# A transformer layer with two experts per token: when the second layer of each token tile runs, where its output is scaled, and what travels with a token's row

## The chip, the cores and the metric

The kernel runs on one core of one Trainium2 chip. The time is device microseconds of one execution, median of three runs. Engines are named as in the profile: PE is TensorE's matmul side and PEld its weight loads, DVE is VectorE, ACT is ScalarE, POOL is GpSimd, SP is SyncE. A small q behind a name (PEldq, DVEq) is that engine's sequencer: register work, loads of a register from memory, waits.

## The reference, cut to what matters

```python
x = layernorm(x + attention(x))                      # 4 x 512 tokens, D = 128, 16 heads
# experts: 8 experts of 128 -> 512 -> 128, two kept for each token
z      = (x - mean) * rsqrt(var + 1e-6)
logits = (z * router_scale + router_bias) @ router_w.T + router_b
gates  = softmax(logits), the two largest, divided by their sum
y_e    = gelu((z * scale_e + bias_e) @ W1_e.T + b1_e) @ W2_e.T + b2_e
x      = layernorm(x + sum over the two kept experts of gate * y_e)
```

All of it is in float32.  The first norm has epsilon 1e-5; the experts' norm of its result has 1e-6, and both are affine functions of the same row before the norm, with two different reciprocal deviations.

## The kernel before

The work has a prologue (weight products), 64 attention steps, a loop over 39 tiles of 128 token rows, and a final norm.

**Attention.** A step k handles one head of one batch element (16 heads, 4 elements). PE computes the row scores of step k+1 (`row_scores`, line 1145), VectorE takes their row maxima (`row_maxima`, L781), GpSimd builds a diagonal of shifts from the maxima and from the column `c_s` (`spread_shift`, L490 to L496), and PE computes the transposed scores and adds the shifts (`scores`, L1129 to L1131 and L1170). The table `MID` says at which step the later pieces of a batch element run: "V" is the reciprocal deviation of the experts' norm on GpSimd, "F" that of the first norm, "Z" the normed rows `z` on ScalarE, "X" the first norm itself, in place in `xs`, on ScalarE (`first_norm`, L685).

**Rows on the way.** A token's row of `z`, with two columns behind its 128 values (where the expert's result goes, and the gate), is sent by GpSimd to two slots in memory (`send_rows`, L535), one per kept expert. Slots of one expert lie together. SyncE fetches slots back in tiles of 128 rows (`fetch_tile`, L386) into 16 buffers `z_in`. Tiles 0 to 7 need only the first two batch elements, 8 to 15 the third too. Tiles 16 to 38 need the last element, its 8 sends, and the last table of tiles ("count", "experts", "slots" on VectorE, L950 to L979).

**Tile loop.** In iteration k the engines do, each in this order:

- PE: first layer of tile k+1 (three matmuls, L1129 to L1131), second layer of tile k-1 (`second_layer`, L1360, four source matmuls, eight in the profile), the register load of the expert number of tile k+2 (L1348), the transpose of tile k+3 (L1296), the transpose of the hidden rows of tile k (L1370).
- ScalarE: the high part of the transposed tile k+3 (L674), gelu of tile k (L738), the gate times the output row of tile k-1 (`scale_y`, L678).
- VectorE: bias onto the hidden rows of tile k+1 (L1061), the low part of the transposed tile k+3 (L1010), bias onto the output of tile k-1 out of PSUM (`add_last_bias`, L1067), the register load of an expert number (L1056).
- GpSimd: `send_y` (L541), which sends the output rows of a tile to the tokens' places.

Semaphores tie them: the second layer of tile k-1 waits for its gelu, a transpose of a tile waits for the low part of the tile before (one PSUM bank), and so on. The rest of the last batch element (its attention output, norm, router, gates, slots) is laid in between by the tables `TILE_PE`, `TILE_ACT`, `TILE_DVE` and `TILE_POOL`, whose keys are the iteration and the place in it.

**End.** When all outputs are sent, they are loaded again (`load_y`), and VectorE adds the first norm and the two expert rows (L1118, L1119), takes moments (L855), and GpSimd and ScalarE finish the last norm, one batch element after another.

## Time and profile before

| what | value |
|---|---|
| median of three runs | 471.49 us (471.32 to 472.07) |
| the profiled execution, its own time | 471.28 us |
| its span, first to last instruction | 469.3 us |
| PE busy / PEld busy | 417.6 us (89%) / 336.9 us (72%) |
| DVE / ACT / POOL busy | 299.6 us (64%) / 224.5 us (48%) / 275.1 us (59%) |
| mean granted TensorE clock | 0.972 of full |

Around the span lie 471.28 - 469.3 = 2.0 us. Of the span, PE's share in the chain of work that ended last is 69%, DVE's 11%, waits on issue 7%, POOL's 6%. The granted clock is full until the last matmuls have gone; it is half where PE is idle at the end, and costs nothing there. PE's busy time counts a matmul until its modelled end, so small gaps between matmuls show better as idle time of PEld.

### The profile page before, as it was taken

Reading aid. Unit: us, or ns where it says so; the run is one execution under the profiler, and the core shown is the slowest. Engines: PE = TensorE matmul, PEld = TensorE weight load, DVE = VectorE, ACT = ScalarE, POOL = GpSimd, SP = SyncE. Lnnn points to the kernel's source line nnn. Section 1 sums busy time; section 2 is a strip of 40 time slices with the busy share of each in tenths; the row PEclk is TensorE's granted clock in tenths of the full one; section 3 lists DMA queues with packets and bytes.
Section 4 is the critical chain, followed back from the end, with each engine's and each line's share of the span. In section 5 each row is a group of like instructions: output and inputs, shape, how many; then the busy total and the mean of one; then the engine's idle time right before and its main releaser. Section 6 shows DMA issues by size and latency. Waiting matters only on the chain.

```text
span 469.3 us, 9380 instructions
## 1 busy us (share of the span) xinstructions
PE 417.6 (89%) x2814; PEld 336.9 (72%) x2814; DVE 299.6 (64%) x1056; ACT 224.5 (48%) x402; POOL 275.1 (59%) x540
## 2 busy tenths in 40 slices
PE   4899998989999899999999999998998999999400
PEld 3687877768787687887777878767676677777300
DVE  7785768667677655756986557794588444444163
ACT  2364544646365554464454446553454454444214
POOL 4199467574774777676579757478137743333322
PEclk9999999999999999999999999999999999999855
DMA  8900444474900000000000130102201231100052
GB/s 271 312 1 1 160 163 167 155 276 135 243 3 0 14 13 18 7 1 1 1 18 16 59 92 1 47 13 73 59 18 47 86 82 47 45 24 24 28 180 88
DMA packets 30591, 35.10 MB, mean 75 GB/s; under 512 B 3008, under 2 KB 20704, under 8 KB 30544
## 3 DMA queue, kind: packets, MB, share of 16 engines
q1 hardware_dynamic: 26640, 27.73, 18.8%
q0 software_dynamic: 2272, 4.69, 2.8%
q10 hardware_dynamic: 1632, 2.10, 1.4%
q8 instruction: 24, 0.39, 0.4%
q14 instruction: 23, 0.19, 0.1%
HBM read 18.64 MB, written 15.87 MB: 74 GB/s over the span
## 4 chain that ended last, share of the span: by engine, by line
PE 69%; DVE 11%; issue 7%; POOL 6%; DMA 3%; ACT 2%; DVEq 1%; POOLq 0%; SPq 0%; ACTq 0%
PE ps_sT L1360 7%; PE ps_o L1183 7%; PE ps_sT L1170 7%; PE ps_sT L1130 6%; PE ps_sT L1131 6%; PE ps_sT L1129 6%; PE ps_rows L1145 6%; PE ps_t L1129 3%; PE ps_t L1131 2%; PE ps_t L1130 2%; PE ps_rows L1129 2%; PE ps_rows L1131 2%; PE ps_t L1296 2%; PE ps_rows L1130 2%; DVE row_scratch L781 2%
## 5 line engine op out<-in xcount | busy, mean ns | idle before, releaser
L781 DVE CUSTOM_DVE_ANT_0 row_scratch<-ps_rows,causal_row 128x256 bf16<-128x256 f32 (+3 forms) x256 | 110.2, 486 | 54.9 <-PE ps_rows L1145 54.5
L625 ACT ACTIVATE p<-ps_sT,p_bias 128x512 f32<-128x512 f32 x64 | 44.0, 687 | 107.5 <-PE ps_sT L1170 107.4
L478 POOL TENSOR_SCALAR_AFFINE_SELECT p<-p 128x256 f32<-128x256 f32 x128 | 50.8, 421 | 55.3 <-ACT p L626 55.0
L1130 PE MATMUL ps_sT<-t_lo,xt_hi 128*128 128x512 f32 (+3 forms) x256 | 82.4, 322 | 0.0
L1131 PE MATMUL ps_sT<-t_hi,xt_lo 128*128 128x512 f32 (+3 forms) x256 | 82.3, 322 | 0.0
L1129 PE MATMUL ps_sT<-t_hi,xt_hi 128*128 128x512 f32 (+3 forms) x256 | 81.4, 318 | 0.3 <-ACT p L625 0.2
L1170 PE MATMUL ps_sT<-diag,onesr 128*128 128x512 f32 (+1 forms) x192 | 72.1, 375 | 3.6 <-POOL diag L496 3.6
L541 POOL DMA_INDIRECT expert_rows<-y_s,z_in x39 | 37.5, 960 | 60.4 <-ACT y_s L678 58.2
L495 POOL TENSOR_TENSOR diag<-ident,shift 128x512 fp32r<-128x512 f32 x64 | 67.1, 1048 | 5.0
L772 DVE SCALAR_TENSOR_TENSOR t_lo<-ps_t,t_bias,t_hi 128x512 fp32r<-128x512 f32 x64 | 47.8, 747 | 31.0 <-ACT t_hi L619 31.0
L619 ACT ACTIVATE t_hi<-ps_t,t_bias 128x512 fp32r<-128x512 f32 x64 | 44.0, 688 | 38.5 <-PE ps_t L1131 38.4
L626 ACT ACTIVATE p<-ps_sT,p_bias 128x768 f32<-128x768 f32 x64 | 57.2, 894 | 0.0
L1130 PEld LDWEIGHTS ps_sT<-t_lo,xt_hi 128*128 128x128 f32 x256 | 48.2, 188 | 7.1
L1129 PEld LDWEIGHTS ps_sT<-t_hi,xt_hi 128*128 128x128 f32 x256 | 48.4, 189 | 4.5 <-issue 0.6
L1360 PEld LDWEIGHTS ps_sT<-w_s,hT 128*128 128x128 f32 x312 | 38.0, 191 | 17.7 <-issue 17.7
L1131 PEld LDWEIGHTS ps_sT<-t_hi,xt_lo 128*128 128x128 f32 x256 | 48.4, 189 | 2.9
L1145 PE MATMUL ps_rows<-xt_hi,t_hi 128*128 128x512 f32 (+3 forms) x256 | 47.9, 309 | 1.7 <-DVE row_max L781 1.7
L1360 PE MATMUL ps_sT<-w_s,hT 128*128 x312 | 44.0, 284 | 3.7 <-ACT hT L738 1.5
L1145 PEld LDWEIGHTS ps_rows<-xt_hi,t_hi 128*128 128x128 f32 x256 | 42.5, 188 | 5.1 <-ACT t_hi L619 2.2
L1170 PEld LDWEIGHTS ps_sT<-diag,onesr 128*128 128x128 f32 x192 | 36.4, 189 | 8.3 <-POOL diag L496 5.3
L1061 DVE TENSOR_TENSOR h_pre<-ps_rows,b_b 128x512 f32<-128x512 f32 x39 | 26.9, 691 | 21.9 <-PE ps_rows L1131 19.8
L1183 PE MATMUL ps_o<-p,v_all 128*32 128x128 f32 (+3 forms) x512 | 37.8, 436 | 0.0
(248 smaller groups left out, 719.2 us busy)
## 6 DMA issues: line engine op xcount, KB each, us to landing
slots<-z_lo SPq DMA_DIRECT2D x8, 1040.0 KB
z_in<-slots SPq DMA_DIRECT2D x39, 65.0 KB, 1.9
w_raw<-in_w1T SPq DMA_DIRECT2D x8, 256.0 KB, 2.8
w_rows<-in_w SPq DMA_DIRECT2D x8, 256.0 KB, 3.0
w_s<-in_w2T SPq DMA_DIRECT2D x8, 256.0 KB, 5.4
b_b<-hidden_biases SPq DMA_DIRECT2D x4, 512.0 KB, 3.8
slots<-z_hi SPq DMA_DIRECT2D x8, 195.0 KB
wkT<-in_wkT SPq DMA_DIRECT2D x4, 258.0 KB, 6.6
```

Of the source, the lines that this page charges most:

```text
L478: ins = pool.affine_select(out=view, in_=view, compare_op=ALU.is_ge, fill=0.0, base=0, pattern=[[0, 2], [1, P]], channel_multiplier=-1)
L495: pool.tensor_tensor(diag[q][:, 0:JT, :], ident_b, shift[:, q, :].unsqueeze(2).to_broadcast([P, JT, P]), ALU.mult)
L626: act.activation(p32[:, g % NP, N:SC], sT[:, N:SC], ACT.Exp, bias=p_bias[:], scale=float(D) ** -0.5).then_inc(s_exp, 1)
L772: dve.scalar_tensor_tensor(t_s[1][:, g % TB, :], ps_t[:], t_bias[:, head_of(g):head_of(g) + 1], t_s[0][:, g % TB, :].bitcast(f32), op0=ALU ...
L781: ins = dve.tensor_tensor_reduce(row_scratch[:, bk, at:at + n], ps_rows[:, bk, at:at + n], causal_row[:, N - n:N], 1.0, 2 * MASKED, ALU.ad ...
L1129: pe.matmul(dst, lhs[0], rhs[0], start=start, stop=False)
L1130: pe.matmul(dst, lhs[0], rhs[1], start=False, stop=False)
L1131: return pe.matmul(dst, lhs[1], rhs[0], start=False, stop=stop)
L1145: ins = pe.matmul(ps_rows[:, bk, at:at + (j + 1) * P], t_s[0][:, g % TB, j * P:(j + 1) * P], xt[0][:, b * N:b * N + (j + 1) * P], start=(a ...
L1170: ins = pe.matmul(sT[:, T_AT[m]:T_AT[m] + n], onesr[:], tiles[:, m * P:m * P + n], start=False, stop=True)
L1183: ins = pe.matmul(ps_o[a * VS:(a + 1) * VS, m * P:N], v_all[:, head_of(g), b * JT + m, :], p32[:, g % NP, T_AT[m]:T_AT[m] + w], start=(m = ...
L1360: ins = pe.matmul(y_bank[k % 2][:, 0:D], hT[:, k % 2, c * P:(c + 1) * P], w2_s[:, bass.ds(e, 1), c, :].rearrange("p a d -> p (a d)"), star ...
```

## The change

Four things are done.

1. The second layer runs two tiles behind (in iteration k that of tile k-2), with three buffers for gelu's result instead of two.
2. The output row is put together in another way. A third column travels with each row of `z`, the ratio of the two deviations, by which `z` becomes the first norm of that row. ScalarE scales the tile's `z` rows by it ahead of gelu (`scale_x`), VectorE adds gate times bias (`add_last_bias`), and then gate times the second layer's result out of PSUM (`gate_y`). The column holds the ratio in one of a token's two rows and zero in the other, so that the sum of its two output rows holds the first norm once. The first norm over `xs` (ScalarE, "X" and four operations in the tile loop) and the final addition of `xs` are gone. GpSimd's `first_rstd` becomes `norm_ratio` (one more small operation, no offset), which writes into `z` and therefore waits until the rows of the element before have been sent. There are 12 instead of 8 buffers for outputs.
3. The prologue's copies of the values on VectorE are split: the shift columns stay ahead, the copies go behind the first maxima and `save_t_lo(1)`.
4. Pieces of the last batch element move: on PE transposing `sa` from behind the second layer of iteration 1 to its end, and the projection to iteration 2 behind the first layer; on ScalarE the copy between the two behind gelu of iteration 1; on VectorE the three table pieces from iterations 7, 8, 9 to 8, 9, 10. GpSimd computes the last element's deviations ahead of the first `send_y`, and sends its rows behind the third `send_y` instead of the fifth.

```diff
-ZW = D + 2
-NZ, NY = 16, 8
+ZW = D + 3
+NZ, NY = 16, 12
...
-        hT = sb("hT", [P, 2, HID], f32)
+        hT = sb("hT", [P, 3, HID], f32)
...
-                    (5, "h"): ["R5"], (6, "h"): ["R6"], (7, "h"): ["count"], (8, "h"): ["experts"], (9, "h"): ["slots"]}
-        TILE_POOL = {0: ["V"], 4: list(range(2 * JT)), 10: ["F"]}
-        X1_AT = 14
+                    (5, "h"): ["R5"], (6, "h"): ["R6"], (8, "h"): ["count"], (9, "h"): ["experts"], (10, "h"): ["slots"]}
+        SENDS_AT = 2
...
-            def first_rstd(b):
+            def norm_ratio(b):
+
                 pool.wait_ge(s_rstd_z[b], 1)
-                if b == LATE:
-                    pool.tensor_scalar(neg_mean[:, b, :], mv[:, b, :, 0], -1.0, None, ALU.mult)
-                link(pool.tensor_scalar(var_eps[:, b, :], mv[:, b, :, 1], 1.0, EPS_LN, ALU.mult, ALU.add))
-                link(pool.tensor_tensor(rstd[:, b, :], var_eps[:, b, :], neg_half[:], ALU.pow))
-                pool.tensor_tensor(offset[:, b, :], neg_mean[:, b, :], rstd[:, b, :], ALU.mult).then_inc(s_sums, 1)
+                if b == 0:
+                    pool.wait_ge(s_cleared, 32 * E)
+                else:
+                    pool.wait_ge(s_sent[b - 1][0], 16 * JT)
+                pool.tensor_tensor(std_z[:], var_eps[:, b, :], rstd_z[:, b, :], ALU.mult)
+                link(pool.tensor_scalar(var_x[:], mv[:, b, :, 1], 1.0, EPS_LN, ALU.mult, ALU.add))
+                link(pool.tensor_tensor(rstd_x[:], var_x[:], neg_half[:], ALU.pow))
+                link(pool.tensor_tensor(z[0][:, :, D + 2], rstd_x[:], std_z[:], ALU.mult))
...
-            def scale_y(k):
-                act.wait_ge(s_yb, k + 1)
-                act.activation(y_s[:, k % NY, :], y_s[:, k % NY, :], ACT.Identity, bias=zero[:], scale=z_in[:, k % NZ, D + 1:D + 2]).then_inc(s_ys, 1)
+            def scale_x(k):
+                if k >= NY:
+                    act.wait_ge(s_yout[k % NY], 16 * (k // NY))
+                act.activation(y_s[:, k % NY, :], z_in[:, k % NZ, 0:D], ACT.Identity, bias=zero[:], scale=z_in[:, k % NZ, D + 2:D + 3]).then_inc(s_xr, 1)
...
             save_t_lo(0)
+            shifts_of_two_tiles(1, banks[V_BANKS[1]])
+            row_maxima(0)
+            save_t_lo(1)
             for i in range(2):
                 values_of_two_tiles(i, banks[V_BANKS[i]])
-            row_maxima(0)
-            save_t_lo(1)
...
             def add_last_bias(k, e):
+                dve.wait_ge(s_xr, k + 1)
+                dve.scalar_tensor_tensor(y_s[:, k % NY, :], e_rows[:, bass.ds(e, 1), :].rearrange("p a d -> p (a d)"), z_in[:, k % NZ, D + 1:D + 2],
+                                         y_s[:, k % NY, :], op0=ALU.mult, op1=ALU.add).then_inc(s_yb, 1)
+
+            def gate_y(k):
                 dve.wait_ge(s_y, k + 1)
-                if k >= NY:
-                    dve.wait_ge(s_yout[k % NY], 16 * (k // NY))
-                dve.tensor_tensor(y_s[:, k % NY, :], y_bank[k % 2][:, 0:D], e_rows[:, bass.ds(e, 1), :].rearrange("p a d -> p (a d)"), ALU.add).then_inc(s_yb, 1)
+                dve.wait_ge(s_yb, k + 1)
+                dve.scalar_tensor_tensor(y_s[:, k % NY, :], y_bank[k % 2][:, 0:D], z_in[:, k % NZ, D + 1:D + 2], y_s[:, k % NY, :],
+                                         op0=ALU.mult, op1=ALU.add).then_inc(s_ys, 1)
...
-                if k >= 1:
-                    add_last_bias(k - 1, experts[k - 1])
+                if k >= 2:
+                    gate_y(k - 2)
+                add_last_bias(k, experts[k])
...
-                link(dve.tensor_tensor(tiles, xs[:, b * JT:(b + 1) * JT, :], y_in[:, b * JT:(b + 1) * JT, 0, :], ALU.add))
-                link(dve.tensor_tensor(tiles, tiles, y_in[:, b * JT:(b + 1) * JT, 1, :], ALU.add))
+                link(dve.tensor_tensor(tiles, y_in[:, b * JT:(b + 1) * JT, 0, :], y_in[:, b * JT:(b + 1) * JT, 1, :], ALU.add))
...
-                if k >= 1:
-                    second_layer(k - 1, experts[k - 1])
-                late(k, "L2")
+                if k >= 2:
+                    second_layer(k - 2, experts[k - 2])
```

The program of TensorE in one tile iteration reads as follows before (L1131 is the last matmul of a first layer, L1360 the second layer, L1348 the expert number, L1296 a tile's transpose; a row with REGISTER_ALU or ISA is register work of the sequencer, and carries the waits):

```order
L1131 MATMUL ps_rows<-w_hi,zT_lo 128x512
L1360 REGISTER_ALU [waits y_plus_bias,gelu_ready]
L1360 MATMUL ps_sT<-w_s,hT 128x128
L1360 ISA
L1348 TENSOR_LOAD tile_ei
L1348 ISA x2
L1296 MATMUL ps_t<-ident,z_in 128x128 [waits tileT_lo_ready,tile_here7]
```

and in the changed kernel (line numbers of that program):

```order
L1130 MATMUL ps_rows<-w_hi,zT_lo 128x512
L1359 REGISTER_ALU [waits y_ready,gelu_ready]
L1359 MATMUL ps_sT<-w_s,hT 128x128
L1359 ISA
L1347 TENSOR_LOAD tile_ei
L1347 ISA x2
L1295 MATMUL ps_t<-ident,z_in 128x128 [waits tileT_lo_ready,tile_here11]
```

The rows and their places are the same; the tile whose gelu (`gelu_ready`) and whose finished output (`y_ready` for `y_plus_bias`) the second layer waits for is one further back.

VectorE in one tile iteration, before (L1061 is the hidden bias, L1010 the low part, L1067 the output's bias, L1056 the expert number):

```order
L1061 TENSOR_TENSOR h_pre<-ps_rows,b_b 128x512
L1010 TENSOR_TENSOR zT_lo<-ps_t,zT_hi 128x128 [waits tileT_hi_ready]
L1067 ISA [waits y_sent2,y_in_bank]
L1067 TENSOR_TENSOR y_s<-ps_sT,bias_rows_of_experts 128x128
L1056 TENSOR_LOAD tile_ei
L1056 ISA x2
L1061 ISA [waits hiddenT_in_bank,hidden_in_bank]
```

and now:

```order
L1055 TENSOR_TENSOR h_pre<-ps_rows,b_b 128x512
L1003 TENSOR_TENSOR zT_lo<-ps_t,zT_hi 128x128 [waits tileT_hi_ready]
L1065 SCALAR_TENSOR_TENSOR y_s<-ps_sT,z_in,y_s 128x128 [waits x_row_plus_bias,y_in_bank]
L1059 ISA [waits x_row_scaled]
L1059 SCALAR_TENSOR_TENSOR y_s<-bias_rows_of_experts,z_in,y_s 128x128
L1050 TENSOR_LOAD tile_ei
L1050 ISA x2
L1055 ISA [waits hiddenT_in_bank,hidden_in_bank]
```

One operation of 128 by 128 is added, and the wait for ScalarE's scaled row stands ahead of the load of the next expert number and of the next hidden bias.

## Rows read from the trace of the kernel before

**Rows 1.** Busy time of each engine in the steady part of the tile loop.
```profile
core 0: us, PE busy (x) PEld busy (x) DVE busy (x) ACT busy (x) POOL busy (x), PEclk, DMA share, GB/s
371.18:430.80 59.62, 57.09 (x353) 43.52 (x353) 25.92 (x66) 29.15 (x70) 23.73 (x28) 1.00 0.17 49
```

**Rows 2.** Weight loads, 371.18 to 430.80 us: busy us, mean ns | idle before them.
```profile
L1360 PEld LDWEIGHTS ps_sT<-w_s,hT 128*128 128x128 f32 x176 | 21.4, 191 | 10.3 <-issue 10.3
L1296 PEld LDWEIGHTS ps_t<-ident,z_in 128*128 128x128 f32 x23 | 3.2, 139 | 4.9 <-issue 4.9
```

**Rows 3.** Timeline of a steady tile: start us, duration us, engine, line.
```profile
390.42 0.28 ACT L674 ACTIVATE zT_hi<-ps_t 128x128 fp32r<-128x128 f32 x1 [1.25 <-PE ps_t L1296]
390.87 0.60 ACT L738 ACTIVATE hT<-ps_rows 128x512 f32<-128x512 f32 x1 [0.17 <-PE ps_rows L1370]
391.36 0.48 ACT L678 ACTIVATE y_s<-y_s,zero,z_in 128x128 f32<-128x128 f32 x1
391.56 0.97 PEld L1360 LDWEIGHTS ps_sT<-w_s,hT 128*128 128x128 f32 x8 [0.46 <-issue]
392.71 0.14 PEld L1296 LDWEIGHTS ps_t<-ident,z_in 128*128 128x128 f32 x1 [0.18 <-issue]
```

**Rows 4.** Timeline of the weight loads of iteration 2, early in the loop.
```profile
337.37 0.19 PEld L1129 LDWEIGHTS ps_rows<-w_hi,zT_hi 128*128 128x128 f32 x1
337.95 1.09 PEld L1360 LDWEIGHTS ps_sT<-w_s,hT 128*128 128x128 f32 x8
338.96 0.14 PEld L1296 LDWEIGHTS ps_t<-ident,z_in 128*128 128x128 f32 x1
339.51 0.19 PEld L1129 LDWEIGHTS ps_rows<-w_hi,zT_hi 128*128 128x128 f32 x1
```

**Rows 5.** L1348, the expert number on PE's sequencer, in iteration 2: durations ns, start.
```profile
L1348 PEldq TENSOR_LOAD <-tile_ei x1: 307/307/307, 337.9 to 337.9; - x1
```

**Rows 6.** Timeline of the stretch with the last table of tiles.
```profile
354.08 0.69 DVE L1061 TENSOR_TENSOR h_pre<-ps_rows,b_b 128x512 f32<-128x512 f32 x1 [0.42 <-issue]
356.41 0.29 DVE L1010 TENSOR_TENSOR zT_lo<-ps_t,zT_hi 128x128 fp32r<-128x128 f32 x1
357.36 0.69 DVE L1061 TENSOR_TENSOR h_pre<-ps_rows,b_b 128x512 f32<-128x512 f32 x1 [0.47 <-issue]
359.99 0.30 PE L1296 MATMUL ps_t<-ident,z_in 128*128 128x128 f32 x1 [0.50 <-DVE zT_lo L1010]
360.50 0.69 DVE L1061 TENSOR_TENSOR h_pre<-ps_rows,b_b 128x512 f32<-128x512 f32 x1 [0.46 <-issue]
363.32 0.69 DVE L1061 TENSOR_TENSOR h_pre<-ps_rows,b_b 128x512 f32<-128x512 f32 x1 [0.31 <-issue]
```

**Rows 7.** Timeline: the last send of rows, the fetch of tile 16, its transpose.
```profile
362.92 0.96 POOL L535 DMA_INDIRECT slots<-z_hi,slot_i  x1 [0.30 <-issue]
366.21 0.34 SPq L386 DMA_DIRECT2D z_in<-slots  x1
371.18 0.14 PEld L1296 LDWEIGHTS ps_t<-ident,z_in 128*128 128x128 f32 x1 [0.25 <-issue]
```

**Rows 8.** Timeline of the last tile.
```profile
439.61 0.97 PEld L1360 LDWEIGHTS ps_sT<-w_s,hT 128*128 128x128 f32 x8 [0.97 <-issue]
440.91 0.29 DVE L1067 TENSOR_TENSOR y_s<-ps_sT,bias_rows_of_experts 128x128 f32<-128x128 f32 x1 [2.04 <-PE ps_sT L1360]
442.00 0.95 POOL L541 DMA_INDIRECT expert_rows<-y_s,z_in  x1 [0.89 <-ACT y_s L678]
```

**Rows 9.** Timeline of the final norm, first batch element.
```profile
450.04 0.69 DVE L1118 TENSOR_TENSOR x_fin<-xs,y_in 128x512 f32<-128x512 f32 x1 [8.84 <-DMA y_in<-expert_rows]
450.76 0.69 DVE L1119 TENSOR_TENSOR x_fin<-x_fin,y_in 128x512 f32<-128x512 f32 x1
```

**Rows 10.** Timeline of the prologue's end.
```profile
18.33 0.48 DVE L820 TENSOR_TENSOR v_all<-ps_sT,row_bias 128x128 f32<-128x128 f32 x2
19.32 0.41 DVE L781 CUSTOM_DVE_ANT_0 row_scratch<-ps_rows,causal_row 128x256 bf16<-128x256 f32 x1
23.13 0.19 PEld L1170 LDWEIGHTS ps_sT<-diag,onesr 128*128 128x128 f32 x1
```

More of the change, by code:

```diff
@@ L163, in post_ln_layer @@
         var_eps = sb("var_eps", [P, B, JT], f32)
-        rstd = sb("rstd", [P, B, JT], f32)
+        var_x = sb("var_x", [P, JT], f32)
+        rstd_x = sb("rstd_x", [P, JT], f32)
+        std_z = sb("std_z", [P, JT], f32)
         rstd_z = sb("rstd_z", [P, B, JT], f32)
@@ L565, in _ @@
                     elif name == "F":
-                        first_rstd(b)
+                        norm_ratio(b)
                 if k in SENDS:
@@ L576, in _ @@
             mask_probabilities(G - 1)
+            late_rstd()
+            norm_ratio(LATE)
             for k in range(NK):
                 send_y(k)
-                for name in TILE_POOL.get(k, []):
-                    if name == "V":
-                        late_rstd()
-                    elif name == "F":
-                        first_rstd(LATE)
-                    else:
-                        send_rows(LATE, name)
+                if k == SENDS_AT:
+                    for n in range(2 * JT):
+                        send_rows(LATE, n)
             for b in range(B):
@@ L710, in _ @@
                         tanh_of_margins(b)
-                    elif name == "X":
-                        for j in range(JT):
-                            first_norm(b * JT + j)
                 if k >= G - 2:
@@ L1112, in _ @@
                 late(k, "y")
-            add_last_bias(NK - 1, experts[NK - 1])
+            for k in range(NK - 2, NK):
+                gate_y(k)
             for b in range(B):
-                dve.wait_ge(s_x1, b + 1)
                 dve.wait_ge(s_yin[b], 16)
                 tiles = x_fin[:, b]
-                link(dve.tensor_tensor(tiles, xs[:, b * JT:(b + 1) * JT, :], y_in[:, b * JT:(b + 1) * JT, 0, :], ALU.add))
-                link(dve.tensor_tensor(tiles, tiles, y_in[:, b * JT:(b + 1) * JT, 1, :], ALU.add))
+                link(dve.tensor_tensor(tiles, y_in[:, b * JT:(b + 1) * JT, 0, :], y_in[:, b * JT:(b + 1) * JT, 1, :], ALU.add))
                 link(moments(b, tiles))
@@ L1412, in _ @@
                 late(k, "T")
-            second_layer(NK - 1, experts[NK - 1])
+            for k in range(NK - 2, NK):
+                second_layer(k, experts[k])
 def lay_out(i):
```

52 lines of the change are left out of this document (22 added, 30 removed).

## The prediction

> **What bounds the kernel now.** I read the page first, then the busy time per stretch, the weight loads of the tile loop, and the timeline of single tiles. PE has the largest share of the chain of waits, in attention and in the tile loop. The attention steps run without gaps on PE and the change hardly touches them; it is decided in the tile loop and after it. From the transpose of tile 16 to that of tile 38 lie 22 tiles in 59.62 us, 2.71 us each [rows 1]. PE looks 96% busy there, but its weight loads sit idle: 10.3 us ahead of the second layer and 4.9 us ahead of the tile's transpose [rows 2], 0.47 and 0.22 us a tile. The page calls both "issue". The timeline of one tile shows what they are: gelu starts at 390.87 and ends at 391.47, and the second layer's first load starts at 391.56, 0.09 us behind [rows 3]. So the second layer waits for gelu of the tile transposed just before, and the sequencer, held at that wait, is late with the expert number that precedes the next transpose. Iteration 2 shows the same 32 instructions with gelu long done: from the first layer's load at 337.37 to the next at 339.51 it takes 2.14 us, with the second layer at 337.95 and the transpose at 338.96 back to back [rows 4]. The two gaps are the difference of 0.57 us.
>
> **The change part by part.** All terms are against the profiled execution's span, 469.3 us.
>
> *Second layer two tiles behind: steady part.* In iteration k gelu of tile k-2 is a whole iteration old. PE's instructions per tile stay the same, so their own time is that of iteration 2, 2.14 us [rows 4]. What could be late next? The sequencer: in iteration 2 the load of the expert number starts at 337.9 [rows 5], when the second layer's first weights are only being loaded [rows 4], so it runs about 1 us ahead and hides the number's 0.31 us and the register work behind it. ScalarE has 0.28, 0.48 and 0.60 us per tile as before [rows 3], now with the row scaled ahead of gelu; 1.36 us of 2.14. VectorE, counted from a tile's transpose (one period before 392.71, so at 390.05): ScalarE's high part ends at 0.65, the scaled row, which starts as the high part drains, at about 1.05. Then come the bias operation, the next expert number and the hidden bias. From low part to hidden bias it takes 0.95 us when nothing is hidden (356.41 to 357.36 [rows 6]); the hidden bias takes 0.69. So the hidden bias starts near 2.0 and ends near 2.7 after the transpose, while the next low part is not due before 2.14 + 0.65 = 2.79. And a hidden bias is needed an iteration later only. I take 2.14: 22 x 2.14 = 47.1 instead of 59.6, **-12.5 us**. Bounds: 2.71 if another wait takes its place (0), 2.46 if of the 0.47 us ahead of the second layer only half goes and the gap ahead of the transpose stays (-5.5), 2.10 at best (-13.4).
>
> The Trainium skill, page "TensorE: Matmul & The Clock Gate", section "Wait — 56ns, not 53.3ns?", has a rule against this: with decoding in the sequencer's program it spends about 62 ns per matmul, which bounds short matmuls. Counted for 16 matmuls and 16 loads of a tile plus the register load it would be an estimate of about 2.5 us a tile, and the term only about -4.6. Iteration 2 did its 32 in 2.14 us in this trace, part of it from a lead; the rule is the reason why the second rival below has a chance of its own.
>
> *The stretch ahead of it.* From the late norm's transpose near 342.3 to 371.18 PE waits for VectorE, which does the router, slots and table of the last element; with a table piece an iteration of VectorE takes 3.14 us (357.36 to 360.50), and PE waits 0.50 us for the low part [rows 6]. The chain up to the late norm is one of latencies (projection, residual, moments, deviation), which the moved pieces leave where it is within 0.1 us; PE only gets there a second layer short. Behind it VectorE has one operation more per tile, about 0.1 us where the expert number is the longer path, and table pieces one iteration later. Following its hidden biases: that of 354.08 comes near 354.5, three iterations' 0.1 later. The iteration behind it has no table piece now and takes 1.3 us (0.61 to the low part, then three short operations). The three with pieces follow, 3.28, 3.14 and 2.82 us before (354.08, 357.36, 360.50, 363.32 [rows 6]) and 0.1 more each: 365.4. The low part of that turn is 1.0 us ahead of it, at 364.4, and 0.4 us behind its start PE can transpose tile 14, near 364.9. Two iterations of 2.14 later, that of tile 16 comes near 369.2; it was 371.18 [rows 7]. Its rows must be there: the last send starts at 362.92 and the fetch at 366.21 [rows 7]; the sends move by the delay of the gates' operations on VectorE, 0.3 us, and the fetch then lands about 2 us later, near 368.6. Just in time. I take 369.3: **-1.9 us**. Bounds: 371.2 (0), and 368.3, where the tile lands if its sends don't move (-2.9).
>
> *End of the loop.* The last transpose to the last send takes 11.2 us (430.8 to 442.00). Behind it PE has two first layers, five second layers and four transposes of hidden rows; in iteration 2 these pieces take 0.58, 1.01 and 0.44 us (the tile's own transpose 0.11) [rows 4]. Ahead of the hidden transposes of tile 38 stand 0.11 + 3 x 0.44 + 2 x 0.58 + 3 x 1.01 = 5.6 us; its gelu ends 0.75 + 0.60 us behind their start, at 6.95, and the second layer of 37 fills the time until 7.06. Its own second layer starts at 7.1, the output is ready for VectorE 1.3 us later (439.61 to 440.91 [rows 8]), 0.29 us of `gate_y`, and 0.28 us to the send, 8.9 in all. ScalarE's scaling, 0.48 us and a hand-over, is off this path. **-2.3 us**, between -1.5 and -3.
>
> *Final norm.* Each element loses one addition of 128 by 512 on VectorE, 450.04 to 450.76 [rows 9], 0.72 us with its link. VectorE runs from 450.04 to 461.8 without a wait but the first, so all four count unless a load or GpSimd's power (1.4 us) sets the pace, which is 2.2 us then: **-2.9 us**, between -2 and -3.
>
> *Prologue.* The value copies, twice 0.48 us and more in all from 18.33, go behind the maxima, which started at 19.32 [rows 10]; they can start 0.8 us sooner. But the first scores use the banks that the copies read, and wait for them until about 21.8; the first scores begin 0.6 before 22.37 and the shifts' product, at 23.13 [rows 10], 0.6 sooner. Steps that wait for weights by DMA do so relative to their own issue, so it stays. **-0.6 us**, between 0 and -0.8.
>
> *At nothing.* Attention without "X" (ScalarE, half idle), `norm_ratio` with one operation of 0.2 us more on GpSimd, which ends it over 1 us before its next diagonal is due; if that cover were gone, 0.3 us for each of three elements. The waits on sent rows are long over there. Queued behind the last element's `norm_ratio` is the first `send_y`, until about 343 instead of 338; nobody waits for it with 12 buffers. After the 8 row sends outputs 3 to 11 are queued, 1.26 us each against 2.14 per tile; with buffers for 12 ScalarE's next use is at least 5 us behind. Rows one word longer: nothing.
>
> Sum: -0.6 - 1.9 - 12.5 - 2.3 - 2.9 = -20.2; span 449.1, with the 2.0 us around it 451.1. The profiled execution is 0.2 us under the median, so **451.3 us**.
>
> **The rivals.**
>
> *The sequencer bounds the tile.* For it: its work is serial, two iterations in a row at full rate occur nowhere in this trace, and each expert number costs 0.31 us plus register work. Against: [rows 4, 5]. Counted at 2.46 us a tile, 7.0 us come back: 458.
>
> *The wait is replaced.* The second layer now waits for `gate_y` of two tiles before it, the transpose for VectorE's low part; if one of them ends as late as gelu did, the tile stays at 2.69. Then 12.5 us and most of the 1.9 are not there: about 465. Against: both are over an iteration old.
>
> *Slower: VectorE chains to ScalarE.* If the next transpose had to follow the whole chain of a tile (high part to 0.63, scaled row 0.48 more, bias and expert number 0.95, hidden bias 0.69, low part 0.29, hand-over 0.1), a tile would take 3.1 us instead of 2.71, from tile 5 on 34 x 0.4 = +13.6; less the final norm, the prologue and 0.7 of the end: +9.4, 481. It decides from the point where VectorE's turn in a tile exceeds PE's 2.71; for it speaks VectorE's stretch at 3.14 [rows 6], against it that its buffers give a transpose a whole tile of slack.
>
> *The change doesn't do what it says.* The late rows could hold back tile 16 by more than PE gained, so the loop starts its fast part later: 3 us later gives 454, inside the range.
>
> **How the numbers follow.** My forecast holds with chance 0.70 (447.5 to 455), the sequencer's bound 0.16, the replaced wait 0.07, slower 0.03, and 0.04 for ends that cancel near the old time. The time is the likeliest's, 451.3. The range, 447.5 to 458, leaves out 0.1 above and little below. A difference of 0.2% (0.9 us) is what a measurement of this kernel can tell from none; faster 0.94, same 0.02, slower 0.04.
>
> **What would show it.** In the changed trace: 22 tiles between the transposes of tiles 16 and 38 in 47 us; no idle time of weight loads ahead of the second layer; the transpose of tile 16 about 2.5 us before 371.2; the last send 8.9 us behind the last transpose; one addition per element at the end. A tile over 2.3 us, or idle time of weight loads without a releaser, would make the prediction wrong.

## The result, and the profile after

The changed kernel takes 450.26 us (median of 4 runs, 450.05 to 451.03) where the kernel before takes 471.78 us in the same comparison: a ratio of 0.955, 95% interval 0.953 to 0.956. The forecast was 451.3 us. The profiled execution took 450.34 us with a span of 448.6 us, 20.7 us less than before. Some rows of the page after:

```profile
span 448.6 us, 9410 instructions
PE 402.6 (90%) x2814; PEld 336.4 (75%) x2814; DVE 310.2 (69%) x1091; ACT 214.3 (48%) x386; POOL 275.7 (61%) x543
```

PE has the same number of instructions and 15 us less busy time, which is no less work: a matmul counts until its modelled end, and fewer of them end into a gap. Busy time says little here; the stretches say all. The transpose of tile 16 comes at 367.98 us, that of tile 38 at 415.06. Busy time per engine between the two, and the weight loads of that stretch (busy, mean ns, idle ahead of them):

```profile
367.98:415.06 47.08, 47.08 (x354) 44.04 (x353) 33.64 (x89) 25.19 (x66) 24.45 (x27) 1.00 0.25 68
L1359 PEld LDWEIGHTS ps_sT<-w_s,hT 128*128 128x128 f32 x177 | 23.2, 191 | 2.0
L1295 PEld LDWEIGHTS ps_t<-ident,z_in 128*128 128x128 f32 x22 | 3.2, 144 | 0.0
```

[Rows 1] had 59.62 us for these 22 tiles, now it is 47.08, 2.14 us each; [rows 2] had 10.3 and 4.9 us of idle time ahead of L1360 and L1296 (now L1359 and L1295), and it is 2.0 and 0.0. One tile of it in the timeline (start, duration, engine, line):

```profile
393.66 0.14 PEld L1295 LDWEIGHTS ps_t<-ident,z_in 128*128 128x128 f32 x1
394.26 0.48 ACT L681 ACTIVATE y_s<-z_in,zero 128x128 f32<-128x128 f32 x1
394.39 0.29 DVE L1003 TENSOR_TENSOR zT_lo<-ps_t,zT_hi 128x128 fp32r<-128x128 f32 x1
394.60 0.34 DVE L1065 SCALAR_TENSOR_TENSOR y_s<-ps_sT,z_in,y_s 128x128 f32<-128x128 f32 x1
394.64 0.59 ACT L730 ACTIVATE hT<-ps_sT 128x512 f32<-128x512 f32 x1
394.80 1.09 PEld L1359 LDWEIGHTS ps_sT<-w_s,hT 128*128 128x128 f32 x8
394.88 0.35 DVE L1059 SCALAR_TENSOR_TENSOR y_s<-bias_rows_of_experts,z_in,y_s 128x128 f32<-128x128 f32 x1
395.71 0.69 DVE L1055 TENSOR_TENSOR h_pre<-ps_rows,b_b 128x512 f32<-128x512 f32 x1 [0.48 <-PE ps_rows L1130]
395.80 0.14 PEld L1295 LDWEIGHTS ps_t<-ident,z_in 128*128 128x128 f32 x1
```

In [rows 3] the second layer's loads began 0.09 us behind the end of gelu. Here they begin at 394.80 while gelu (394.64 to 395.23) still runs: it is another tile's. VectorE waits for PE ahead of the hidden bias (0.48 us here) as it did before: 12.5 us in the 22 tiles then, 11.5 now. What has gone is its wait for ScalarE's high part, 21.4 us in the 22 tiles before and 2.5 now; the first row is of the kernel before (371.18 to 430.80 us), the second of the changed one (367.98 to 415.06 us):

```profile
L1010 DVE TENSOR_TENSOR zT_lo<-ps_t,zT_hi 128x128 fp32r<-128x128 f32 x22 | 6.4, 292 | 21.4 <-ACT zT_hi L674 21.4
L1003 DVE TENSOR_TENSOR zT_lo<-ps_t,zT_hi 128x128 fp32r<-128x128 f32 x22 | 6.4, 291 | 2.5
```

The whole way, each piece from one trace less the same piece from the other (sums of starts, us):

| piece | before | after | difference | forecast |
|---|---|---|---|---|
| start to the first row scores (L1145, now L1144) | 17.62 | 16.53 | -1.09 | 0 |
| from there to the row scores of step 5 | 23.36 | 22.92 | -0.44 | -0.6 |
| from there to the transpose of tile 0 | 279.10 | 278.59 | -0.51 | 0 |
| tile 0 to tile 16 | 51.10 | 49.94 | -1.16 | -1.9 |
| tile 16 to tile 38 | 59.58 | 47.08 | -12.50 | -12.5 |
| tile 38 to the last send | 11.24 | 9.03 | -2.21 | -2.3 |
| last send to the first final addition | 8.04 | 8.18 | +0.14 | 0 |
| final norm to the end of the span | 19.26 | 16.33 | -2.93 | -2.9 |

### The profile page after: what moved, and what is told of

Its sections match the earlier page's. It is cut to its first block, busy times and chain, and to the rows that moved or that the text cites. A ratio compares the mean times of both kernels' runs of the same rounds, so it can differ in the third digit from the quotient of the medians.

```text
span 448.6 us, 9410 instructions
## 1 busy us (share of the span) xinstructions
PE 402.6 (90%) x2814; PEld 336.4 (75%) x2814; DVE 310.2 (69%) x1091; ACT 214.3 (48%) x386; POOL 275.7 (61%) x543
## 4 chain that ended last, share of the span: by engine, by line
PE 69%; DVE 11%; POOL 7%; issue 6%; DMA 3%; ACT 2%; DVEq 1%; POOLq 0%; SPq 0%; ACTq 0%
PE ps_o L1182 8%; PE ps_sT L1169 7%; PE ps_sT L1129 7%; PE ps_sT L1130 7%; PE ps_sT L1128 6%; PE ps_rows L1144 6%; PE ps_sT L1359 6%; PE ps_t L1128 3%; PE ps_t L1129 2%; PE ps_t L1130 2%; PE ps_rows L1128 2%; DVE row_scratch L768 2%; PE ps_rows L1130 2%; PE ps_rows L1129 2%; POOL diag L495 2%
## 5 line engine op out<-in xcount | busy, mean ns | idle before, releaser
L1144 PE MATMUL ps_rows<-xt_hi,t_hi 128*128 128x512 f32 (+3 forms) x256 | 48.0, 309 | 1.1 <-DVE row_max L768 1.1
L1144 PEld LDWEIGHTS ps_rows<-xt_hi,t_hi 128*128 128x128 f32 x256 | 42.6, 188 | 4.3 <-ACT t_hi L621 1.5
L1359 PEld LDWEIGHTS ps_sT<-w_s,hT 128*128 128x128 f32 x312 | 40.4, 191 | 3.1
L1359 PE MATMUL ps_sT<-w_s,hT 128*128 x312 | 41.1, 275 | 0.0
```

The source lines that it names most:

```text
L1144: ins = pe.matmul(ps_rows[:, bk, at:at + (j + 1) * P], t_s[0][:, g % TB, j * P:(j + 1) * P], xt[0][:, b * N:b * N + (j + 1) * P], start=(a ...
L1359: ins = pe.matmul(y_bank[k % 2][:, 0:D], hT[:, k % 3, c * P:(c + 1) * P], w2_s[:, bass.ds(e, 1), c, :].rearrange("p a d -> p (a d)"), star ...
```

## The experiments

All times are medians; the kernel before had 471.1 to 471.4 us beside them. The changed kernel's 450.26 is the measure for variants of it.

**The distance alone undone.** `second_layer` and `gate_y` one tile behind, the rest as changed.

```diff
-                if k >= 2:
-                    second_layer(k - 2, experts[k - 2])
+                if k >= 1:
+                    second_layer(k - 1, experts[k - 1])
```

> The changed kernel with the second layer, and gate_y, of tile k-1 again in iteration k; all else as changed. Theory (the wait for gelu was the gap): both gaps of the weight loads come back, 0.47 and 0.22 us a tile, and gelu comes about 0.1 us later than before, since the scaled row now stands ahead of it on ScalarE: a tile of 2.7 to 2.85 us instead of 2.14, 22 of them +12.5 to +15.5, the end of the loop +1: 464 to 467 us. Rival (the gain came from the scaling leaving the path behind the output, or from the moved pieces): a tile of 2.14 to 2.2 us, 450 to 453 us.

Measured: 468.33 us, a tile 2.79 us. Weight loads of the 22 tiles, and the stretch:

```profile
369.70:431.15 61.45, 57.13 (x352) 43.51 (x353) 33.73 (x88) 25.25 (x66) 24.96 (x27) 1.00 0.19 51
L1359 PEld LDWEIGHTS ps_sT<-w_s,hT 128*128 128x128 f32 x176 | 21.4, 191 | 12.1 <-issue 12.1
L1295 PEld LDWEIGHTS ps_t<-ident,z_in 128*128 128x128 f32 x23 | 3.2, 139 | 4.8 <-issue 4.8
```

Both gaps are back, the first with 0.08 us a tile more than in [rows 2], since the scaled row stands ahead of gelu on ScalarE. Undoing two lines takes back 18 of 21.5 us: the size of a tile and the mechanism are shown. It came out 1.3 us above the expected range: the end of the loop grew by 1.6 us, 10.66 instead of 9.03, where 1 was expected, and the stretch from tile 0 to tile 16, which the sum left out, by 1.5.

**The distance alone done.** The kernel before with the second layer, output bias and scaling two tiles behind and three gelu buffers.

```diff
-                if k >= 1:
-                    second_layer(k - 1, experts[k - 1])
+                if k >= 2:
+                    second_layer(k - 2, experts[k - 2])
...
-                    scale_y(k - 1)
+                    scale_y(k - 2)
...
-                    add_last_bias(k - 1, experts[k - 1])
+                    add_last_bias(k - 2, experts[k - 2])
```

> The kernel before with only one part of the change: the second layer, the output bias and the scaling run two tiles behind, with three gelu buffers. Theory: a tile takes 2.14 us, -12.5 for the steady part; the end of the loop gains 2.2 less the scaling that stays on its path (0.8), -1.4; the stretch ahead gains 0.5 to 1; final norm and prologue as before: 471.5 - 14.7, 455.5 to 458.5 us. Rival (the two-tile distance pays only with the row put together ahead of gelu, since ScalarE's scaling and the send still hang on the second layer): a tile over 2.3 us, above 461 us.

Measured: 463.61 us. Tiles behind tile 19 take 2.14 us, as the theory says, but the time is 5.1 us above the expected range, and the rival's number fits for a reason that it doesn't name. Between the transposes of tiles 6 and 7 lie 8.98 us. GpSimd there, and what PE's weight loads did:

```profile
342.18 0.97 POOL L541 DMA_INDIRECT expert_rows<-y_s,z_in  x1 [11.62 <-ACT y_s L678]
343.19 1.05 POOL L510 TENSOR_TENSOR rstd_z<-var_eps,neg_half 128x4 f32<-128x4 f32 x1
345.51 0.42 PEld L1211 LDWEIGHTS ps_o<-ident,z_lo 128*128 128x128 f32 x4 [3.46 <-issue]
346.85 2.01 PEld L1217 LDWEIGHTS ps_o<-rw_s,saT 128*128 128x128 f32 x8
345.90:352.00 6.10, 6.10 (x28) 5.79 (x27) 3.21 (x11) 1.80 (x5) 1.03 (x1) 0.51 0.03 11
376.00:380.00 4.00, 3.53 (x15) 3.25 (x16) 1.18 (x3) 1.25 (x3) 3.21 (x6) 0.59 0.35 101
```

The last element's deviation (L510) stands behind the first send of outputs, and that send now comes an iteration later: 342.18 instead of 338.04 us. PE waits 3.46 us for the normed rows. Then TensorE runs 6.1 us at half of full speed, 1.2 GHz (the granted clock is the number behind POOL's busy time, 0.51): the router's eight loads take 2.01 us, where the eight of a second layer take 0.97 [rows 3]. The same once more at tile 16 (the last row), for whose rows PE's weight loads wait 2.16 us.

**And with GpSimd's order.** The same kernel with the deviation ahead of the first send, and the late rows behind the third send.

```diff
-        TILE_POOL = {0: ["V"], 4: list(range(2 * JT)), 10: ["F"]}
+        TILE_POOL = {2: list(range(2 * JT)), 10: ["F"]}
...
+            late_rstd()
             for k in range(NK):
                 send_y(k)
```

> The kernel before with the second layer two tiles behind, as in only_two_behind, and in addition GpSimd's order of the change: the last element's deviation ahead of the first send of outputs instead of behind it, the last element's rows behind the third send instead of the fifth. Theory (what only_two_behind lost against its forecast is the deviation queued behind a send that now comes an iteration later, 4.1 us, and the late rows, both with a fall of TensorE's clock behind the wait): transpose of tile 16 near 370 us instead of 376.5, 22 tiles of 2.14, 9.8 us to the last send, 27.4 us behind it: 455.5 to 458.5 us. Rival (TensorE's and ScalarE's pieces, which still stand in their old places, cost it): 460 to 463 us.

Measured: 457.08 us, within the theory; tile 16 at 368.82 us, 22 tiles in 48.39. Moving one instruction of 1 us and a batch of sends is worth 6.5 us between the two medians; the runs don't part the two moves, but tiles 6 and 7 lie 4.33 us apart here and 8.98 there. The 1.3 us over 47.08 lie ahead of tile 19, where ScalarE's in-order queue holds the first norm (which the change drops) in front of a high part; it waits 2.71 us there for GpSimd's offset.

**Is the third gelu buffer needed?**

```diff
-        hT = sb("hT", [P, 3, HID], f32)
+        hT = sb("hT", [P, 2, HID], f32)
...
-                wait(act, s_y, k - 2)
+                wait(act, s_y, k - 1)
```

> The changed kernel with two gelu buffers instead of three. gelu of tile k then has to wait for the second layer of tile k-2. Theory: in program order that second layer stands ahead of the hidden transposes for which gelu waits anyway (its loads end at 413.0 us, gelu starts at 413.9), so nothing changes: 450.3 us, within 0.5. Rival (the third buffer carries the gain, since the end of the second layer comes late for ScalarE): gelu 0.1 to 0.4 us later a tile; as the second layer has over a tile of slack, the cost would show only at the end and in the stretch with the table, 451 to 454 us.

Measured: 450.29 us. The third buffer makes no difference that these runs can tell: the second layer of tile k-2 has read its buffer when gelu of tile k starts, 394.30 against 395.20 us:

```profile
368.59:415.62 47.03, 47.03 (x354) 44.05 (x353) 33.47 (x89) 25.22 (x66) 24.38 (x26) 1.00 0.25 69
393.21 1.09 PEld L1359 LDWEIGHTS ps_sT<-w_s,hT 128*128 128x128 f32 x8
395.20 0.58 ACT L730 ACTIVATE hT<-ps_sT 128x512 f32<-128x512 f32 x1
```

**How near is PE's sequencer?** A second load of the same number per tile.

```diff
                     experts.append(expert_of_tile(k + 2))
+                    expert_of_tile(k + 2)
```

> The changed kernel with the expert number of each tile loaded twice on TensorE's sequencer. In the changed kernel the sequencer's load runs 1.2 us ahead of the transpose at tile 16, gains 0.25 us a tile (its own cycle is 1.88 us) and is then held at 2.0 us. Theory (the sequencer has 0.26 us to spare a tile): a second load costs its 0.30 us, 0.15 of register work and hand-overs, 0.5 to 0.6 in all, so the cycle is 2.4 to 2.5 us and the tile becomes as long once the lead is used up: +5 to +8 us, 455 to 458 us. Rival A (the matmuls alone set the tile and the lead hides any register work): 450.3 us. Rival B (the sequencer is already the bound): all 0.5 to 0.6 us a tile are seen, +13 or more over 39 tiles, 463 us.

Measured: 462.81 us, +12.5; a tile takes 2.58 us.

```profile
371.42:428.10 56.68, 52.24 (x352) 45.27 (x352) 33.69 (x89) 25.26 (x66) 23.96 (x26) 1.00 0.19 54
L1359 PEld LDWEIGHTS ps_sT<-w_s,hT 128*128 128x128 f32 x176 | 23.0, 191 | 1.9
L1295 PEld LDWEIGHTS ps_t<-ident,z_in 128*128 128x128 f32 x22 | 3.1, 139 | 8.0 <-issue 8.0
L1347 PEldq TENSOR_LOAD <-tile_ei x3: 304/307/317, 373.3 to 375.8; - x3
```

The first and the last of the three loads are the second loads of two successive tiles, 2.5 us apart; the two loads of one tile start 0.65 us apart. So the sequencer's own cycle, 1.88 us in the changed kernel, plus 0.65 for the second load makes 2.53 of the 2.58 us. The time is 4.8 us above the theory's range and falls on rival B's number, 463 us. Rival B (the sequencer is the bound already) is not what happened all the same: a load of 0.65 us made a tile 0.44 us longer, so 0.2 us of it were hidden, and in the changed kernel the sequencer gains on the tiles until it is held. The theory's mechanism holds, and it was under-sized: the load costs more than 0.5 to 0.6 us, the tiles are as long from tile 16 on, with no lead to use up first, and the stretch ahead of it is 1.45 us longer too. Another 1.6 us of the 13.3 between the two profiled executions lie in attention, where the program is the same: the granted clock was 0.52 from 100 to 102 us and 0.63 from 102 to 104 us, where the changed kernel has 1.00. In the changed kernel the load stands at these times; the transposes behind it come at 370.12, 372.26, 374.40 and 393.66:

```profile
L1347 PEldq TENSOR_LOAD <-tile_ei x1: 307/307/307, 368.7 to 368.7; - x1
L1347 PEldq TENSOR_LOAD <-tile_ei x1: 305/305/305, 370.6 to 370.6; - x1
L1347 PEldq TENSOR_LOAD <-tile_ei x1: 301/301/301, 372.5 to 372.5; - x1
L1347 PEldq TENSOR_LOAD <-tile_ei x1: 298/298/298, 391.7 to 391.7; - x1
```

The lead grows from 1.4 to 1.9 us in two tiles and stays at 2.0. So the forecast's rival of the sequencer was 0.26 us a tile away, no more.

The prediction cites the Trainium skill, "TensorE: Matmul & The Clock Gate", section "Wait — 56ns, not 53.3ns?", for about 62 ns of sequencer time per matmul where the sequencer's program decodes. Counted there over 16 matmuls and 16 weight loads with one register load, it is an estimate of 2.5 us a tile. This trace does not agree with that count: the cycle is 1.88 us.

**How near is VectorE?** One more operation of 128 by 128 per tile.

```diff
+                if k >= 4:
+                    dve.scalar_tensor_tensor(x_fin[...], e_rows[...], z_in[..., D + 1:D + 2], onesr[...], op0=ALU.mult, op1=ALU.add)
```

> The changed kernel with one more operation of 128 by 128 on VectorE per tile from tile 4 on, 0.34 us, into a place that nobody reads. It tells how far VectorE is from setting the tile. Theory (in the steady part VectorE waits 0.48 us a tile for TensorE's first layer, so there the operation is free; ahead of tile 16 VectorE has no such idle time, and 11 tiles pay 0.25 to 0.3 us each): tile 16 2.5 to 3.3 us later, tiles of 2.14 us behind it, 453 to 453.7 us. Rival (the chain high part, low part, outputs, expert number, hidden bias is the loop that sets the tile too): tiles of 2.3 us and more also behind tile 16, 456 us or more.

Measured: 450.69 us, and tile 16 lies 49.93 us behind tile 0 (49.94 in the changed kernel). Neither theory nor rival: it is free everywhere.

```profile
397.09 0.35 DVE L1059 SCALAR_TENSOR_TENSOR y_s<-bias_rows_of_experts,z_in,y_s 128x128 f32<-128x128 f32 x1
397.36 0.39 DVE L1111 SCALAR_TENSOR_TENSOR x_fin<-bias_rows_of_experts,z_in,onesr 128x128 f32<-128x128 f32 x1
397.96 0.69 DVE L1055 TENSOR_TENSOR h_pre<-ps_rows,b_b 128x512 f32<-128x512 f32 x1 [0.21 <-issue]
L1050 DVEq TENSOR_LOAD <-tile_ei x2: 300/304/309, 395.0 to 397.1; - x2
```

Ahead of each hidden bias VectorE's own sequencer loads an expert number: from 397.1 to the bias at 397.96 are 0.8 us, and the engine works through its queue meanwhile. By these rows an operation issued ahead of that load would be hidden up to about 0.5 us, an estimate: the 0.35 us of the added one and the 0.21 us that are still idle.

**The table pieces** back in iterations 7, 8 and 9.

```diff
-(8, "h"): ["count"], (9, "h"): ["experts"], (10, "h"): ["slots"]}
+(7, "h"): ["count"], (8, "h"): ["experts"], (9, "h"): ["slots"]}
```

> The changed kernel with the three table pieces on VectorE in iterations 7, 8, 9 again instead of 8, 9, 10. Theory (VectorE's work up to tile 16 is the same, and the late rows land near 367.2 us, so neither order can gain): transpose of tile 16 at 367.6 to 368.4 us instead of 367.98, 450.3 us within 0.4. Rival A (in the changed order VectorE waits 0.74 us for TensorE ahead of the piece of iteration 9, which this order avoids): 0.7 us sooner, 449.6 us. Rival B (the pieces ahead of tile 8's rows delay GpSimd's sends): over 1 us later, 451.5 us.

Measured: 450.68 us; tile 16 at 368.01, tile 0 to tile 16 in 50.18 us. The 0.24 us more are not told from nothing: the same stretch takes 49.60 to 49.94 us in the six profiles whose tile loop is that of the changed kernel.

**The prologue's copies** ahead of the maxima again.

```diff
-            shifts_of_two_tiles(0, banks[V_BANKS[0]])
             save_t_lo(0)
-            shifts_of_two_tiles(1, banks[V_BANKS[1]])
-            row_maxima(0)
-            save_t_lo(1)
             for i in range(2):
+                shifts_of_two_tiles(i, banks[V_BANKS[i]])
                 values_of_two_tiles(i, banks[V_BANKS[i]])
+            row_maxima(0)
+            save_t_lo(1)
```

> The changed kernel with the prologue's value copies on VectorE ahead of the first maxima again, as before. Theory (the copies delayed the first diagonal): the row scores of step 0 come 0.8 us later behind those of the prologue (3.53 instead of 2.74 us), a part of it is made good by step 5, where the changed kernel lies 0.44 us ahead: 450.6 to 451.0 us. Rival (a later wait in attention takes all of it): 450.3 us, within 0.2.

Measured: 452.41 us (451.37 to 452.54), +2.1: three times the upper end of the theory. PE's wait, and the two stretches of 2 us behind it (the granted clock is the number behind POOL's busy time). The first row names ScalarE, whose high part ended at 19.08 us; VectorE's last maximum, which the second names, ends at 19.95:

```profile
20.07 0.70 PEld L1143 LDWEIGHTS ps_rows<-xt_hi,t_hi 128*128 128x128 f32 x4 [2.16 <-ACT t_hi L621]
20.10 0.83 PE L1143 MATMUL ps_rows<-xt_hi,t_hi 128*128 128x512 f32 x4 [1.75 <-DVE row_max L768]
21.00:23.00 2.00, 2.00 (x6) 1.52 (x6) 1.75 (x9) 0.75 (x2) 1.11 (x3) 0.50 0.82 311
23.00:25.00 2.00, 2.00 (x10) 1.81 (x9) 2.00 (x2) 0.46 (x1) 1.84 (x4) 0.67 0.07 18
```

The copies hold back VectorE's maxima, and with them PE's next row scores: its weight loads sit idle for 2.16 us, 1.49 in the changed kernel, and behind the wait TensorE's clock is down to half. The first row scores to those of step 1 take 8.88 us instead of 6.66. Of four profiles with the copies first, two show that fall (this one and only_two_behind) and two do not (the kernel before, 7.35 us, and two_behind_pool_order); of the ten with the copies behind, none. The other executions point the same way: three of this variant's four have a mean granted clock of 0.970 or 0.971, and the fourth, with 0.977, is the fastest, 451.37 us. The trace on which the forecast rested was one without it, and the term of 0.6 us was read from it.

**Another end.** From its trace the changed kernel's end was rebuilt in four steps. end_rebuilt: GpSimd adds the rows of elements 2 and 3; ScalarE takes a square root and VectorE the reciprocal, instead of GpSimd's power; the last element is scaled by two engines. end_again: reciprocal and offset one place later on VectorE. end_again_split_loads: loads in halves, in order. end_without_gpsimd: all additions on VectorE again, roots placed between scalings.

```diff
# end_rebuilt
-            for b in range(B):
-                last_rstd(b)
+            for b in (2, 3):
+                pool.tensor_tensor(x_fin[:, b], y_in[..., 0, :], y_in[..., 1, :], ALU.add)
...
+                act.activation(var_eps[:, b, :], var_eps[:, b, :], ACT.Sqrt)
...
+                dve.reciprocal(rstd_f[:, b, :], var_eps[:, b, :])
# end_again: scale_of_rows(b - 1), reciprocal and offset, between bn_stats and bn_aggr of b
# end_again_split_loads
-            for b in (0, 2):
-                sp.dma_start(*load_y(b)).then_inc(s_yin[b], 16)
+            for b in range(B):
+                sp.dma_start(*load_y(b, 0)).then_inc(s_yin[b], 16)
# end_without_gpsimd
-            for b in (2, 3):
-                pool.tensor_tensor(x_fin[:, b], y_in[..., 0, :], y_in[..., 1, :], ALU.add)
```

> The changed kernel with another end: GpSimd adds the two rows of elements 2 and 3 while VectorE does elements 0 and 1; the reciprocal deviation is a square root on ScalarE and a reciprocal on VectorE instead of GpSimd's power (1.4 us, 1.0 for the last element); the last element's rows are scaled half on ScalarE, half on VectorE. Theory (VectorE's queue of four elements and the tail behind it set the end): two additions of 0.72 less, 0.3 a time more for reciprocal and offset (the negated mean goes), the tail behind the last moments 0.6 and 0.8 us shorter: -2 to -3 us, 447.3 to 448.3 us. Rival (VectorE and GpSimd slow each other where both work, or the rows of elements 2 and 3 land too late for the addition to be ahead): less than 1 us, 449.5 to 450.3 us.

> The kernel of end_rebuilt with the reciprocal and the offset of an element placed between the row statistics and the aggregation of the next one on VectorE, where the square root is done. Theory (in end_rebuilt VectorE waited 0.27 to 0.41 us for ScalarE's square root three times with nothing else to do): -0.6 to -1.0 us against 448.6, so 447.6 to 448.0 us; the 1.1 us that VectorE loses beside GpSimd's additions stay. Rival (VectorE isn't what the end waits for any more, but GpSimd's additions, 1.24 us each): no change, 448.6 us.

> The kernel of end_again with each element's final rows loaded in two halves, one on each queue, in the order of the elements, instead of elements 0 and 2 on one and 1 and 3 on the other. Theory (element 0 shares the transfer with element 1 now and lands 4.8 us behind its issue): alone it lands 3.5 to 4.0 us behind it, the later ones no later than now, so 0.8 to 1.3 us less: 446.4 to 447.1 us. Rival (the time to landing is latency and the halves share the engines all the same): within 0.3 of end_again.

> The kernel of end_again_split_loads with all four additions back on VectorE and nothing left to do for GpSimd behind its last send; the roots on ScalarE are placed so that none queues behind a whole scaling; the last element is scaled one quarter on ScalarE, three on VectorE. In the traces so far: beside GpSimd's additions VectorE lost 0.4 and 0.8 us in two small operations, ScalarE's roots came up to 1.3 us late behind a scaling, and GpSimd's closing instruction takes 6.1 us in the changed kernel, where it is what ends the program (448.4 us, SyncE's last wait 446.5). Theory (VectorE's pitch of 2.5 us an element sets the end, the last scaled row 11.3 us behind the landing of element 0 instead of 12.4, SyncE's wait for the output closes): 446.6 to 447.2 us. Rival (two more additions of 0.72 us cost VectorE more than the collision did): 448 to 448.6 us.

Measured: 448.64, 448.27, 447.84 and 447.63 us (447.63: 446.79 to 448.69, ratio to the kernel before 0.950, interval 0.948 to 0.952). The first step gained 1.6 us, 0.3 short of its range, and not as thought. From the first final addition to the last scaled row it takes 11.65 us (11.9 in the changed kernel). What it gained lies behind. GpSimd's closing instruction, first in the changed kernel, then in end_rebuilt,

```profile
L110 POOLq DRAIN  x1: 6133/6133/6133, 442.2 to 442.2; - x1
```

```profile
L110 POOLq DRAIN  x1: 8112/8112/8112, 438.0 to 438.0; - x1
```

ends at 448.4 us in the changed kernel, 5.9 us behind GpSimd's last operation and 1.6 us later than SyncE is done; in end_rebuilt it ends at 446.1 us, 2.7 us ahead of SyncE, and from the first final addition to the end of the span are 14.46 us instead of 16.33. (The profiled execution of end_rebuilt is its slowest, 450.76 us: from 100 to 104 us, in attention, its granted clock was 0.67 and then 0.50.) The second step stayed short of its range by 0.3 us, and its trace shows no gain: the way to the last scaled row takes 12.31 us, 0.66 more than in end_rebuilt. VectorE beside GpSimd's additions in end_again:

```profile
433.31 0.38 DVE L1138 BATCH_NORM_AGGREGATE mv<-bn 128x2 f32<-128x6 f32 x4
434.94 2.48 POOL L591 TENSOR_TENSOR x_fin<-y_in 128x512 f32<-128x512 f32 x2 [10.41 <-DMA y_in<-expert_rows]
435.64 0.58 DVE L1123 SCALAR_TENSOR_TENSOR offset_f<-mv,rstd_f 128x4 f32<-128x4 f32 x1
436.54 0.90 DVE L1140 TENSOR_SCALAR var_eps<-mv 128x4 f32<-128x4 f32 x1
438.47 0.16 DVE L1123 SCALAR_TENSOR_TENSOR offset_f<-mv,rstd_f 128x4 f32<-128x4 f32 x1
442.69 0.18 DVE L1122 RECIPROCAL rstd_f<-var_eps 128x4 f32<-128x4 f32 x1 [1.32 <-ACT var_eps L740]
```

The same operation takes 0.58 us while GpSimd adds, and 0.16 afterwards. The Trainium skill ("SBUF — State Buffer", section "Terms") has the two engines share a pair of ports that one of them holds for a whole instruction, while the other is blocked. The rows agree only in part: two small operations took longer, but the reciprocal of 128 by 4 at 435.43 us, also beside GpSimd's addition, took 0.18 us, as at 442.69. The last row is a new wait: the root queues behind ScalarE's scaling. Splitting the loads brought element 0 in 4.1 instead of 4.9 us, and 0.4 us in all, where 0.8 to 1.3 were expected; 447.84 us lies outside the theory's range and its rival's. The last step brought another 0.2, of 0.6 to 1.2 expected: its way to the last scaled row is 11.24 us, as the theory had it, but the time again lies between theory and rival, and two of its five runs lie above 448.4. So the last three steps together are worth about 1.0 us, and each one alone is not told apart from nothing. The best kernel is 2.6 us (0.6%) faster than the changed one; the runs show that well, but not which of its parts does it, beyond GpSimd's closing instruction, which ends earlier.

## Why the prediction was right, and where it was not

*Steady part.* -12.5 forecast, -12.50 in the trace, and one_behind takes it back. The 2.14 us read off iteration 2 [rows 4] is the tile, to the third digit. One reading was loose: the two gaps, 0.47 and 0.22 us, make 0.69, not the difference of 0.57; the eight weight loads themselves take 0.97 us behind a gap and 1.09 without one.

*The sequencer.* It runs ahead, as the forecast had it from [rows 4, 5], but by 1.4 to 2.0 us where about 1 us was forecast; the loads' starts show that the rival was 0.26 us a tile away. The chance of 0.16 for it was not too much.

*VectorE.* The whole turn (low part to hidden bias) has room: the added operation, and one more, cost nothing. The slower rival, a chain through VectorE and ScalarE of 3.1 us, is refuted by that and by the tile of 2.14 us; the replaced wait by the idle times of the weight loads, 2.0 and 0.0 us in 22 tiles.

*The stretch ahead of tile 16* is the step that missed: -1.16 instead of -1.9. It was worked out as a chain of VectorE's hidden biases, with 0.1 us a tile for the added operation and 3.4 us for the first turn with a table piece. The two later turns with a piece take 3.21 and 2.86 us, 0.07 and 0.04 more than before, and by one_more_vector_op an added operation is hidden by the number's load, so the 0.1 us was too much. But two pieces of the chain were longer than forecast. The bias that was put at 354.5 comes at 352.80, which is 0.3 us later when both are counted from tile 0. The first turn with a table piece takes 3.76 us:

```profile
354.19 0.69 DVE L1055 TENSOR_TENSOR h_pre<-ps_rows,b_b 128x512 f32<-128x512 f32 x1
356.40 0.29 DVE L1003 TENSOR_TENSOR zT_lo<-ps_t,zT_hi 128x128 fp32r<-128x128 f32 x1
357.95 0.69 DVE L1055 TENSOR_TENSOR h_pre<-ps_rows,b_b 128x512 f32<-128x512 f32 x1 [0.74 <-PE ps_sT L1369]
```

From low part to bias are 1.55 us here and 0.95 in [rows 6]. The row names PE, but VectorE's sequencer was late by itself. Its load of the expert number takes 0.45 us instead of 0.30, and the register work behind it starts 0.9 us behind the load's start, where it does so after 0.3 us in the kernel before (356.6 and 356.9):

```profile
L1050 DVEq TENSOR_LOAD <-tile_ei x1: 447/447/447, 356.6 to 356.6; - x1
L1050 DVEq FUSED_REGOPS  x1: 190/190/190, 357.5 to 357.5; - x1
```

That is 0.5 of the 0.6 us; what slows the load stays open. With the pieces moved (pieces_earlier) tile 16 comes no sooner. The fetch of tile 16 is issued at 365.1 us and lands about 2 us later, so without this loss tile 16 could have come 0.8 us sooner at most.

*End of the loop and final norm.* -2.21 for -2.3, and -2.93 for -2.9. The second was right for a reason that the forecast didn't have: the span ends with GpSimd's closing instruction, 5.9 us behind its last operation in both kernels, and that operation moved with VectorE: 13.11 us behind the first final addition before, 10.21 now.

*Prologue.* -0.44 at step 5 for -0.6. Where the clock falls, the copies cost more: 2.1 us between the medians of values_first and the changed kernel, four executions each. How often the kernel before falls so, its one profile (without a fall) doesn't show.

*What no step had, and luck.* The first row scores come 1.09 us sooner, in code that is the same in both kernels. In the 14 profiles of this study they lie between 16.37 and 17.62 us, the same kernel or not, so this is a scatter of executions, not an effect. It goes with the moment at which PE's weight loads become twice as quick, here four of them in the kernel before and in the changed one:

```profile
9.80 0.98 PEld L1315 LDWEIGHTS ps_sT<-wkT,wqT 128*128 128x128 f32 x4
```

```profile
9.97 0.55 PEld L1314 LDWEIGHTS ps_sT<-wkT,wqT 128*128 128x128 f32 x4
```

The granted clock reads full in both, so the cause stays open. With this 1.1 us and the 0.5 us of attention taken out, the profiled difference is 19.1 us against 20.2 forecast. So the forecast's own terms were 1.1 us too large in sum, 0.7 of it ahead of tile 16, and the scatter made it good: that the total came within 1.0 us is in part luck, the steady part of the loop is not.

## What to carry to other kernels

When an engine's loop has a gap of "issue", look for what ended just ahead of it, and for one iteration of the same loop in which that had ended long before: its length is the forecast. A distance of one more tile is only worth it if nothing that the critical chain needs is queued behind the operation that now comes later: here a GpSimd instruction of 1 us behind a send instead of ahead of it goes with 4.65 us more between two tiles. Test the margin of each engine next to the bound by doubling its smallest item; a free operation on the "full" engine and a dear register load on the "idle" sequencer are both things that busy shares don't tell.

## What the runs showed of the hardware that was not expected

- GpSimd's closing instruction ends 5.9 us behind its last operation, in both kernels (where it ended the program) and in all four variants of the end; in end_rebuilt, where GpSimd's last operation comes earlier, the span ends 1.9 us sooner behind the first final addition, though the last scaled row comes only 0.2 us sooner.
- A loaded register number costs 0.65 us of PE's sequencer (0.30 of it the load), and 0.8 us on VectorE from the load to the operation behind it, in which the one added operation of 0.35 us was free.
- Behind PE's wait of 3.46 us in the loop TensorE worked 6.1 us at half clock. Behind shorter waits it did so in some executions and not in others: behind 2.16 us at tile 16 of only_two_behind, behind 2.15 or 2.16 us in the prologue with the copies first in two of four profiles, and behind 2.09 or 2.10 us in attention in end_rebuilt and second_number_load, but not in end_without_gpsimd.
- GpSimd's addition of 128 by 512 takes 1.24 us against VectorE's 0.69, and some small VectorE operations beside it take 0.4 to 1.1 us longer (1.27 instead of 0.17 us in end_rebuilt), others not.
